# The adapter layer and the retention layer written as one program, with three small operands extended by zero rows

**Trace summary.** One profiled execution on the slowest core, in us unless ns is written; L12 is line 12 of the kernel. 1 busy time (PEld: TensorE's weight loads), 2 busy tenths in 40 slices (PEclk: granted clock), 3 DMA queues, 4 the chain that ended last, 5 costly groups with the idle time before them and its releaser, 6 DMA issues. The chain is left out here.

```text
span 1685.8 us, 22398 instructions
## 1 busy us (share of the span) xinstructions
PE 1517.5 (90%) x6976; PEld 1055.1 (63%) x6976; DVE 931.3 (55%) x2063; ACT 738.5 (44%) x2055; POOL 519.9 (31%) x496
## 2 busy tenths in 40 slices
PE   3989998989969999998999999988745999999998
PEld 1667776777754555567788797753523666664555
DVE  7787988888844423223535445533676555553321
ACT  3778787788841111102344353421323555553110
POOL 2566568777640000002343342210000333320000
PEclk9999999999979999999999999976867999999999
DMA  4201000200026000001000000022020000000000
GB/s 181 96 15 57 4 4 1 77 1 1 2 73 293 0 1 0 0 0 57 1 1 1 1 1 26 1 94 83 41 101 2 1 1 1 1 1 1 0 13 13
DMA packets 9749, 52.76 MB, mean 31 GB/s; under 512 B 1813, under 2 KB 3877, under 8 KB 6560
## 3 DMA queue, kind: packets, MB, share of 16 engines
q1 hardware_dynamic: 9040, 50.50, 7.8%
q0 software_dynamic: 160, 0.68, 0.2%
q10 hardware_dynamic: 432, 0.15, 0.0%
HBM read 50.94 MB, written 1.05 MB: 31 GB/s over the span
## 5 line engine op out<-in xcount | busy, mean ns | idle before, releaser
L1204 DVE TENSOR_TENSOR l0f_hidden<-l0f_product,bank 128x512 f32<-128x512 f32 x48 | 33.0, 687 | 155.3 <-PE bank L1040 155.3
L1089 ACT ACTIVATE l0f_silu<-bank 128x512 f32<-128x512 f32 x48 | 28.7, 597 | 202.8 <-PE bank L1029 202.8
L769 POOL TENSOR_TENSOR l0a_stepped<-l0a_y,l0a_m 128x512 f32<-128x512 bf16 x64 | 76.2, 1191 | 107.5 <-DVE l0a_m L571 107.2
L791 POOL TENSOR_TENSOR l0a_head_rstd<-l0a_head_var,all_minus_half 128x4 f32<-128x4 f32 x96 | 101.0, 1056 | 13.8 <-DVE l0a_head_var L590 13.7
L2081 PE MATMUL bank<-l3a_f_xn_t,all_weights_b 128*128 128x512 f32 (+1 forms) x208 | 94.0, 594 | 1.7 <-DVE all_weights_a L2264 1.7
L722 ACT ACTIVATE l0a_work<-bank,l0a_neg_max 128x128 f32<-128x128 f32 x256 | 90.2, 368 | 6.8 <-DVE l0a_neg_max L603 6.6
L1029 PE MATMUL bank<-l0f_xn_t,all_weights_b 128*128 128x512 f32 x192 | 91.7, 600 | 0.0
L442 PE MATMUL bank<-all_ident,l0a_work 128*128 128x128 f32 x384 | 61.4, 283 | 33.6 <-DVE l0a_work L598 32.5
L1566 DVE TENSOR_TENSOR all_weights_a<-bank,all_cols 128x512 f32<-128x512 f32 x64 | 44.1, 690 | 85.8 <-PE bank L1423 85.6
L1051 PE MATMUL bank<-all_weights_a,l0f_hidden 128*128 128x256 f32 x384 | 90.5, 378 | 0.0
L1029 PE MATMUL bank<-l0f_xn_t,all_weights_a 128*128 128x512 f32 x192 | 90.2, 592 | 0.0
(11 more groups left out here) (405 smaller groups left out, 3871.0 us busy)
## 6 DMA issues: line engine op xcount, KB each, us to landing
all_weights_a<-in_l_w_q SPq DMA_DIRECT2D x2, 2048.0 KB, 15.0
all_weights_b<-in_l_e_gate SPq DMA_DIRECT2D x1, 3072.0 KB, 10.2
all_weights_a<-in_l_e_up SPq DMA_DIRECT2D x4, 768.0 KB, 9.2
all_weights_a<-in_l_e_down SPq DMA_DIRECT2D x1, 3072.0 KB, 17.9
all_weights_b<-in_l_w_qx SPq DMA_DIRECT2D x1, 2048.0 KB
all_weights_b<-in_l_w_proj_x SPq DMA_DIRECT2D x1, 2048.0 KB, 17.5
all_weights_b<-in_l_w_proj SPq DMA_DIRECT2D x1, 2048.0 KB, 8.8
all_weights_b<-in_l_w_q SPq DMA_DIRECT2D x1, 2048.0 KB
```

The lines of the kernel that those rows point to most:

```text
L769: done = g.tensor_tensor(stepped[:, 0:n], value, step, ALU.add)
L791: g.tensor_tensor(head_rstd[:, m % 2, :], head_var[:, m % 2, :], res.minus_half[:, 0:HU], ALU.pow)\
```

**Starting point.**

| what | value |
|---|---|
| time, median of 3 runs | 1685.47 us (1683.97 to 1686.34) |
| time of the profiled execution | 1687.65 us |
| span of the profiled execution | 1685.8 us |
| TensorE (PE) busy | 1517.5 us, 90% |
| TensorE weight loads (PEld) busy | 1055.1 us, 63% |
| VectorE (DVE) busy | 931.3 us, 55% |
| ScalarE (ACT) busy | 738.5 us, 44% |
| GpSimd (POOL) busy | 519.9 us, 31% |
| chain that ended last | PE 14%, POOL 3%, DVE 2%, issue 2%, ACT 1% of the span |

**Reference program.**

```python
# layer 1, feed-forward: E = 8 adapters of rank R = 16
xn = layernorm(x)                                # per token, eps 1e-5
p = softmax(xn @ Wr + br + 3.0 * (1 - 1 / 625))  # 8 logits a token
w = top_two(p); w = w / w.sum()                  # all other weights are 0
h = relu(xn @ Wd + bd)                           # 8 x 16 = 128 hidden values
x = x + (h * repeat(w, 16)) @ Wu + w @ bu

# layer 2, attention: 2 heads of 128, keys and values from a context
xn = layernorm(x)
q, k, v = xn @ Wh, ctx @ Wh, ctx @ Wh            # per head
S = sum over tiles of (q^T k) * decay            # 128 x 128 per head
S = S / max(|S|, 1)
y = groupnorm(S @ v, eps=0.001) * gamma + beta
x = x + (y * relu(xn @ Wg)) @ Wo

# layer 2, feed-forward: both weights are first rounded to -1, 0, 1 by their RMS
```

**Change tried.** The two programs become one. TensorE works on pairs of tiles and in another order: the four key products are put between the hidden values and the transpose of the router's weights; the projections up are followed directly by the retention layer's transposes, queries, gates and scores, pair by pair, with the value products between them. VectorE normalizes a pair for the retention layer one pair after it has added the adapters' result to it. The router's transposed weights, the bias rows and the selector have 128 rows, 120 of them zero, where they had 8. The group norm's mean and deviation are applied by ScalarE as it copies the mix out of PSUM, gamma and beta (now columns) as it copies the transposed mix; the gates are made transposed. The moments of a tile are written in place. The loads of layer 3's feed-forward weights move from the retention program to layer 2's feed-forward program. The diff of the helpers, the calls and the operands:

```diff
@@ -140,10 +139,7 @@
         v.bn_stats(res.stats[:, i, :], tile_of(src, t))
     v.drain()
     for i, t in enumerate(tiles):
-        v.bn_aggr(res.new_moments[:, i, :], res.stats[:, i, :])
-    v.drain()
-    n = len(tiles)
-    v.tensor_copy(res.moments[:, bass.ds(tiles[0], n), :], res.new_moments[:, 0:n, :])
+        v.bn_aggr(res.moments[:, t, :], res.stats[:, i, :])
     v.drain()
...
-def layer1_adapters(nc, top, res, w, ternary, before):
+
+    def round(self, eng, scratch, i):
+        eng.tensor_scalar(scratch, self.flat[i], self.inv_rms[:, i:i + 1], ROUND_INT, ALU.mult, ALU.add)
+        eng.drain()
+        eng.tensor_scalar(scratch, scratch, ROUND_INT, 1.0, ALU.subtract, ALU.min)
+        eng.drain()
+        eng.tensor_scalar(self.ternary[i][:], scratch, -1.0, None, ALU.max)
+        eng.drain()
...
             ternary = TernaryWeights(Memory(nc, three_phases), res)
-            if phases >= 4:
-                layer1_adapters(nc, top, res, w, ternary,
-                                loader(res, w, "l2_w1", "l2_w2", "l2_heads", "l2_ctx_t", "l2_gate", "l2_out", "l2_decay"))
             if phases >= 5:
-                layer2_retention(nc, top, res, w, ternary,
-                                 loader(res, w, "l3_e_gate", "l3_e_up", "l3_route", "l3_e_down"))
+                adapters_and_retention(nc, top, res, w, ternary,
+                                       loader(res, w, "l2_heads", "l2_ctx_t", "l2_w1", "l2_w2", "l2_gate", "l2_decay", "l2_out"))
             if phases >= 6:
-                layer2_ternary(nc, top, res, w, ternary, loader(res, w, "l3_w_q", "l3_w_o"))
+                layer2_ternary(nc, top, res, w, ternary, loader(res, w, "l3_w_q", "l3_e_down", "l3_route", "l3_e_gate", "l3_e_up", "l3_w_o"))
...
+def pad_rows(matrix):
+
+    return np.concatenate([matrix, np.zeros((P - matrix.shape[0], matrix.shape[1]), matrix.dtype)])
...
-    a["l1_f_bu"] = i["L1_ffn_bu"]
+    a["l1_f_bu"] = pad_rows(i["L1_ffn_bu"])
     a["l1_route"] = by_partition(i["L1_ffn_Wr"])
-    a["l1f_select"] = selector(8, 16)
+    a["l1f_select"] = pad_rows(np.repeat(np.eye(8, dtype=np.float32), 16, axis=1))
```

More of the change, by code:

```diff
@@ L2464, in layer1_adapters @@
[L2464 to L2536, removed]
-                v.wait_ge(relu_done, h + 1)
-                v.wait_ge(spread, h + 1)
-                v.tensor_tensor(hidden[:, h, :], relu[:, h, :], spread_banks[h][:], ALU.mult).then_inc(hidden_done, 1)
-            for k in range(TILES // 2):
-                v.wait_ge(up_made, k + 1)
-                xt = res.x[:, 2 * k:2 * k + 2, :].rearrange("p a n -> p (a n)")
-                v.tensor_tensor(xt, xt, out_banks[k % 2][:], ALU.add).then_inc(x_done, 1)
-                token_moments(v, res, res.x, [2 * k, 2 * k + 1])
@@ L2605, in _, with turn_pair @@
         @block.tensor
         def _(pe):
-            for k in ("heads", "gate", "out", "ctx_t", "decay"):
-                pe.wait_ge(res.loaded["l2_" + k], 16)
-            def product(n):
-                kind, h, half = products[n]
-                if n >= 3:
-                    pe.wait_ge(made_kept, n - 2)
-                bank = ring[n % 3]
+            def turn_pair(bank, source, p):
+                for i in range(2):
+                    for c in range(KC):
+                        at = (i * KC + c) * P
+                        mm = pe.transpose(bank[:, at:at + P], source[:, 2 * p + i, c * P:(c + 1) * P], res.ident[:])
+                return mm
@@ new lines, in turn_rows, with queries @@
+            def turn_rows(p):
+                pe.wait_ge(rows_ready, p + 1)
+                if p < 2:
+                    pe.wait_ge(hidden_done, 2)
+                else:
+                    pe.wait_ge(xn_ready, p - 1)
+                turn_pair(pair_banks[p % 2], rows, p).then_inc(rows_turned, 1)
+            def queries(p):
+                pe.wait_ge(xn_ready, p + 1)
+                if p < 2:
+                    pe.wait_ge(relu_done, 2)
+                else:
+                    pe.wait_ge(q_kept, p - 1)
+                for h in range(2):
+                    mm = pe.matmul(wide_banks[p % 2][:, h * WIDE:(h + 1) * WIDE], w_heads[:, h, :],
+                                   xn_t[:, h, p * WIDE:(p + 1) * WIDE], start=True, stop=True)
+                mm.then_inc(q_made, 1)
@@ new lines, in _ @@
+            for h in range(HALVES):
+                spread_weights(h)
[15 more added lines that the diff above has]
+            gates_of(2)
@@ L2679, in _ @@
+            scores(2)
[12 more added lines that the diff above has]
+                project_out(p)
         @block.scalar
         def _(act):
-            for n in range(12):
-                if n == 8:
-                    norm.scalar(act)
-                kind, h, half = products[n]
-                act.wait_ge(made, n + 1)
-                act.activation(home[kind][:, h, half * HALF:(half + 1) * HALF], ring[n % 3][:], ACT.Copy).then_inc(made_kept, 1)
@@ L2701, in _, with row_pair @@
         @block.vector
         def _(v):
-            ternary.mean_square(v, res.banks[7])
-            norm.vector(v)
-            v.wait_ge(norm.turned, TILES)
-            ternary.round(v, rows[:, :, :].rearrange("p a n -> p (a n)"))
+            def row_pair(out, scale, p):
+                for t in (2 * p, 2 * p + 1):
+                    done = v.tensor_scalar(out[:, t, :], res.x[:, t, :], res.moments[:, t, 0:1], scale[:, t:t + 1],
+                                           ALU.subtract, ALU.mult)
+                return done
@@ L3047, in lay_out @@
     a["l1_w_o"] = by_partition(i["L1_xattn_o_w"])
[L3048 removed]
+    for row in ("L1_xattn_vi_b", "L1_xattn_o_b", "L1_ffn_br"):
         a[row] = i[row].reshape(1, -1)
```

344 lines of the change are left out of this document (192 added, 152 removed), and 2 rows, old and new, of the table VECTORS.

**Predicted.** The prediction took chains of small steps, and TensorE at half clock, to bound the 109.5 us stretch, with no single engine filling it. Its gains, 10 + 14 + 8 = 32 us, gave 1653 us, range 1644 to 1667.

**Outcome.** The edit saved 2.2% of the run time.

The kernel after takes 1647.76 us (median of 4 runs, 1647.25 to 1650.83), beside 1685.57 us for the kernel before on the same chip (1683.97 to 1686.34, 4 runs). The ratio is 0.9781, with a 95% interval of 0.9764 to 0.9798: 37.8 us less. The profiled execution took 1647.25 us.

The account below looks back on a forecast made before the run.

Parts of the forecast that it names:

- The projections up: Projections stage, 25.5 us at 0.51 of the clock: ends near 12 us at full clock, some 10 us less with spread.
- the two reasons: Projections' clock stays up: key products fill TensorE during VectorE's work on the weights; zero rows fill spread and bias matmuls.
- VectorE was to set the end of the projections: Projections: VectorE, at an estimated 2.9 us a pair for addition, moments and rows, sets the end near 12 us.
- From the last addition to the mix: Key products to rounding, 29 us in a row before: about 17 us stay, about 12 less, plus 2 for the border.
- the border: Between the adapters' and retention programs: losing it in the merge removes 2 us more.
- Behind the mix: From the mix to the next program, 30 us: ScalarE takes the norm's scaling, 22 us remain, 8 less.
- filling the pipe: Behind the mix: about 11 us, beside 11 us for four pairs of gate, addition and moments.
- The sum: Whole kernel: 10 + 14 + 8 = 32 us less, so 1653 us.
- The three terms: Projections with spread 10 us less, projections to mix with border 14, mix to next program 8.
- the third term: From the mix to the next program: 30 us become 22, 8 us less.
- The forecast of a slower kernel: Clock low from projections through retention, TensorE's 25 us become 50, pair-order waits, late loads: 1692 us; slower given 0.03.

Follow-up runs that it names:

- 8 rows grouped: Kernel after with 8 rows in spread and bias matmuls, each pair of tiles running its two 128-row matmuls first, then the two of 8: 1659.79 us, one run.

**Why the prediction was right, and which term it lacked.**

The main cause of the 37.8 us is the merge of the two programs with its new order, worth 21.6 us in the traces. The kernel before was also run with the zero rows and with each tile's moments written in place, but left as two programs: it needs 96.26 us from the adapters' first instruction to the next program, where the kernel after needs 74.63, and 1672.09 us in all against 1647.76. Of the 21.6 us, 14.5 lie ahead of the mix and 7.1 behind it, where the norm's scaling also went to ScalarE. The second cause is TensorE's clock in the projections up, which the zero rows hold: given to the kernel before alone, they take 9.4 us from the same stretch.

- **The projections up, expected 10 us less with the spread, measured 10.9** (2.4 from the adapters' first instruction to the first projection, 8.5 from there to the last addition). They were expected to run at the full clock since key products fill TensorE beforehand and zero rows fill the operands. The clock was right (0.50 before, 1.00 after), and of the two reasons only the second was borne out. With 8 rows put back into the kernel after, the clock falls in the midst of the projections, with no pause of TensorE's since the first of them, and the kernel takes 1663.95 us, 16.2 more. With 128 rows given to the kernel before, its projections take 8.45 us instead of 18.51 and the kernel 1676.15 us, 10.5 less. With the key products moved behind the projections, the clock stays at 1.00. The Trainium skill, "TensorE: Matmul & The Clock Gate", section "What's actually happening", says that the clock gate goes by how busy TensorE has been. By that rule the kernel before should have left the low clock: it was busy 18.47 of 18.51 us at 0.50. The trace and both runs with changed rows disagree, so the measurement decides: with 8 rows in half of the matmuls the clock stayed low or fell, and with 128 rows it came back or held. A second effect of the zero rows was not foreseen. Where a 128-row and an 8-row matmul take turns, two instructions start every 0.63 us at the full clock, and every 0.43 us with equal rows; the trace shows idling of 0.33 us ahead of the weight loads in the first case and none with equal rows. With 64 rows in the bias matmuls the 0.63 us stay, the clock stays at 1.00 as well, and the kernel takes 1651.30 us in one run: some 3 us of the zero rows' worth are the closer spacing, the rest is the clock.
- **VectorE was to set the end of the projections, 12 us after they begin with the last pair's own work; measured 11.9.** The last pair's moments end at 1152.03 us, the first projection starts at 1140.13. The additions of the pairs start 2.7 us apart on average, where 2.9 was estimated. TensorE's 32 instructions took about 7 us, as expected. The last addition itself starts 10.05 us after the first projection; in the two-program kernel with 128 rows, where VectorE has no rows to make in between, it is 8.45 us.
- **From the last addition to the mix, expected 14 us less with the border, measured 15.2.** The reason holds. TensorE was busy 27.0 of 33.0 us and is busy 17.6 of 17.8, so 9.4 us of its work went elsewhere or ran faster, and 5.8 us of idling went away. From the first projection to the mix the forecast leaves 12 and 17 us, 29 in all; measured are 27.85. When VectorE makes the retention layer's rows only after the last addition, TensorE waits 3.52 us and comes back at the low clock: 5.7 us more up to the mix, 7.3 in the whole stretch, and 1657.14 us for the kernel. With the key products behind the projections the stretch takes 3.7 us more.
- **Behind the mix, expected 8 us less, measured 8.8.** The forecast had 11 us for filling the pipe and 11 for four pairs; the first addition starts 11.1 us after the mix, and from there to the next program 10.4 us pass. But two things are in the 8.8. Removing the copy of the moments alone takes this stretch from 30.26 to 28.10 us, and the forecast had no such term. The rest, 28.60 us in the two-program kernel with zero rows and moments in place against 21.46, is VectorE's relief by ScalarE and the work in pairs; which of them gives how much was not tried.
- **The missing term: the copy of the moments.** The sum was 32 us and the measured gain 37.8. The three terms came out 2.9 us larger than forecast, 34.9 in all, and as much again lies outside the stretch. Each token's moments were copied by VectorE wherever x is updated, 35 times in the kernel before, and the prediction gave this nothing. The kernel before without the copy takes 1678.91 us, 7.7 less (4 to 9 by the interval). About 2.2 us of that are those behind the mix. Layer 0's attention ends 1.6 to 4.1 us earlier in all eight profiles without the copy than in the two with it. Measured alone, the copy is worth about the 5.8 us that the forecast lacked; without its 2.2 us behind the mix the third term would have been 6.6, under the 8 that were forecast.
- **The forecast of a slower kernel did not come.** Its 1692 us rested on the low clock through the dense retention work, on waits from the order by pairs, and on late loads. The clock there was 1.00, since TensorE reached it at the full clock and without a pause, and the next program took 62.86 us with the loads moved into it, 62.58 without.

Not everything is settled. The profile of the kernel after reaches the adapters' program 4.25 us earlier than that of the kernel before. How much of this is the copy and how much is variation between executions stays open: the profiles with the copy reach it at 1118.29 and 1119.06 us, those without at 1114.44 to 1119.30. And there are two prices for the zero rows, 10.5 us on the kernel before and 16.2 on the kernel after. In the stretch of the change they are 9.4 and 13.1 us, and nearly all of the difference lies behind the projections, where the merged kernel with 8 rows loses another 3.5 us, 2.2 up to the mix at a clock of 0.92 for 1.00 and 1.3 behind it at 0.85 for 0.92; the rest is outside the stretch, in code that is the same. Which share the spread's rows have beside those of the bias was not tried.

**What to carry to other kernels.**

Where a matmul contracts over few rows and alternates with full ones, look at the granted clock of that stretch: filling the operand with zero rows to the neighbours' count cost TensorE nothing here, brought the instructions closer (two every 0.43 us where it was 0.63) and kept the higher clock, 9.4 and 13.1 us in the two kernels in which it was tried. Where two programs follow each other, start the second part's first pair as soon as the first part has finished it: a pause can cost more than its own length when the clock falls in it, as here 5.7 us for a wait of 3.52. And price a helper that all stages call, such as a 0.17 us copy, for the whole kernel and not for the stage that the change is about.

**What the runs showed of the hardware.**

- The clock falls without a wait. In the kernel after with 8 rows in the spread and the bias matmuls, TensorE had waited for nothing since 1140.31 us, and its pairs went from 0.71 us at 1142.19 to 1.22 us at 1142.83, and stayed there for the rest of the projections. The instructions before and after the fall are the same, half of them with 8 rows. With 64 rows in the bias matmuls and 128 in the spread the clock stayed.
- A change of row count between neighbouring matmuls spaces them wider: with 8 or with 64 rows beside 128, two instructions start 0.63 us after the two before; with 128 beside 128, 0.43 us. With 8 rows and half as many changes, four start in 1.06 us. The weight loads of two instructions with 8 rows appear in the trace as 0.29 us with 0.33 us of idling ahead, and those with 128 rows as 0.41 us beside the running matmul.
- The same program does not always get the same clock. Between 770 and 900 us, in code that all the kernels share but for the copy of the moments, the granted clock was 0.97 in five profiles (the kernel before as it is and with 128 rows; the kernel after with the keys late, with the rows late and with 8 rows grouped) and 0.99 in the other five. Merged kernels whose earlier layers are the same reached the merged program between 1114.75 and 1119.30 us. In the next program, which is the same in all of them, the clock was 0.72 in the profile of the kernel after and 0.73 in the variant with 64 rows, with 62.86 and 62.81 us, and 0.59 to 0.62 in the other four variants, with 64.90 to 64.92 us. A difference under 5 us between two single executions of this kernel therefore has to be looked for in the stretch of the change.
